# A sixteen-batch transformer kernel: the loop's jump ahead of the batch barrier, six norms in halves, constants multiplied at more places

## The chip, the cores and the metric

The kernel runs on one core of a Trainium2 chip. That core has TensorE (PE in the profile: matmuls, with PEld for its weight loads), VectorE (DVE), ScalarE (ACT), GpSimd (POOL) and SyncE (SP), which here issues every DMA. The metric is the device time of one execution in microseconds, smaller is better.

## The reference

An input `x` of 16 batches, 512 tokens each and 128 wide, goes through four residual stages; per batch and with everything in float32:

```python
xn = layernorm(x); x = x + attn0(xn) + ffn0(xn)   # covariance attention; causal attention, then rms norm and a mixture of 4 experts
xn = layernorm(x); x = x + attn1(xn) + ffn1(xn)   # attention with position slopes; gelu, layernorm, ternary weights
xn = layernorm(x); x = x + attn2(xn) + ffn2(xn)   # state-space scan of 16 states; rms norm, attention, 8 experts of which 1 is taken
xn = layernorm(x); x = x + attn3(xn) + ffn3(xn)   # layernorm, differential attention over heads; three +-1 layers
# layernorm: (x - mean) / sqrt(var + eps);   rms norm: x / sqrt(mean(x * x) + eps) * weight
```

The batches are independent of each other.

## The kernel before

All weights stay on the chip. One batch at a time is worked on, transposed: 128 features on the partitions, 512 tokens along the free dimension. Every engine has its own program, a loop `Fori(0, NB)` over the 16 batches, written out by hand and joined by semaphores. `did` counts an instruction up on its engine's semaphore and gives it a name, `wait_for` waits for a name (`v_` VectorE, `a_` ScalarE, `p_` TensorE, `g_` GpSimd), `own` waits for all of the engine's own work so far.

**Order of a batch.** (1) The attentions `l0` and `f0` in one stream, then `v_f0_x1`, rms norm `r2`, router and experts, ending in `v_l0_x`. (2) Layernorm `n1`, the projections of `l1` and the feed-forward `f1`, attention `l1`, ending in `v_l1_x`. (3) Layernorm `n2`, rms norm `r3`, projections of `f2` and of the scan, attention `f2` with the first states of the scan, gate, rms norm `r4`, the eight experts beside the other states, ending in `v_m2_x`. (4) Layernorms `n3` and `n4`, head attention, `n5`, and the head of the next batch (its first norm, projections and splits, called with the tag `next`), ending in `v_out`, the transposes `p_store` (L937), ScalarE's copy `a_store` (L1804) and SP's store (L420).

**The barrier between batches.** Behind its last instruction each compute engine counts `batch_ended` up and waits for `batch_begun` at `b + 2`, still at the loop's end; then comes the loop's jump back. SP issues the gathers of the next batch's `l0` (24 DMAs of 64 KB, L341, then 12 of 16 KB in `variances`, L347 and L348, counted on `gathered_a`) and the store, then waits for 23 counts, clears the 23 semaphores (L444), counts `batch_begun` up and goes on with the next input (L351). Each wait instruction takes two of the waits.

**An attention** (`attend`). Two passes run in one TensorE stream. The first pass (`first`, a front) puts scores into a ring of two pairs of banks, from which VectorE takes one maximum for each of 32 fronts of an attention (L993). After every eight of them `peak` transposes the maxima, VectorE copies them (L1004), GpSimd splits them and SP places them. The second pass runs 7 pairs of fronts behind (`LAG`): a lap is four `second` tiles with four exponentials of ScalarE (L1537), and the mixing of the lap before. An attention has 16 laps; in the last 7 laps of a stream no fronts are left, and in `f2` `spread_beside` is called in them, twice a lap.

**A norm.** For a layernorm TensorE multiplies by a matrix of 1/128 (the mean), VectorE subtracts, ScalarE squares, TensorE multiplies again (the variance), ScalarE takes Ln and Exp(-0.5 .), VectorE multiplies. An rms norm starts at the square. Each step waits for the whole of the step before. A float32 matmul stands as two matmul records. `idle(bank, n)` issues n bf16 matmuls of constants (L466) into a bank that nobody reads; with `spare` a norm has 5 of them behind the mean and 7 behind the variance.

## Time and profile before

| | |
|---|---|
| median of 3 runs | 9563.55 us (9562.04 to 9564.07) |
| the profiled execution | 9569.32 us, its span 9567.5 us |
| mean granted TensorE clock | 0.850 of full speed |
| PE busy | 7222.8 us, 75% of the span |
| DVE busy | 5641.6 us, 59% |
| ACT busy | 4109.8 us, 43% |
| POOL busy | 2018.0 us, 21% |

The time is that of sixteen batches in a row with a few us of set-up ahead of them (the first matmul of the loop stands at 100.9 us). Busy is the sum of an engine's instructions, so no engine is busy all the time: within a batch the work is a chain that changes its engine at nearly every step. The granted clock is a mean over stretches at 2.4 GHz (1.00) and at 1.2 GHz (0.50).

### The profile page before, as it was taken

Reading aid. Unit: us, or ns where it says so; the run is one execution under the profiler, and the core shown is the slowest. Engines: PE = TensorE matmul, PEld = TensorE weight load, DVE = VectorE, ACT = ScalarE, POOL = GpSimd, SP = SyncE. Lnnn points to the kernel's source line nnn. Section 1 sums busy time; section 2 is a strip of 40 time slices with the busy share of each in tenths; the row PEclk is TensorE's granted clock in tenths of the full one; section 3 lists DMA queues with packets and bytes.
Section 4 is the critical chain, followed back from the end, with each engine's and each line's share of the span. In section 5 each row is a group of like instructions: output and inputs, shape, how many; then the busy total and the mean of one; then the engine's idle time right before and its main releaser. Section 6 shows DMA issues by size and latency. Waiting matters only on the chain. (4 is left out here: it accounts for less than half of the span.)

```text
span 9567.5 us, 126140 instructions
## 1 busy us (share of the span) xinstructions
PE 7222.8 (75%) x50004; PEld 3223.8 (34%) x50004; DVE 5641.6 (59%) x7138; ACT 4109.8 (43%) x7525; POOL 2018.0 (21%) x2182
## 2 busy tenths in 40 slices
PE   5778777787777877778777777777777777777777
PEld 2333333333333333333333333233332333333333
DVE  4574665746657465573755747557375573755647
ACT  3434444344443444444444444454344543445434
POOL 1131211302113031130311303112031120312203
PEclk9888887888888888788897888888888888888888
DMA  2110011000111001110010100101101011010110
GB/s 57 15 25 10 16 18 23 17 10 16 18 23 17 9 16 22 20 17 9 16 25 17 17 12 13 25 17 18 15 11 24 17 18 15 12 22 17 18 14 18
DMA packets 154615, 172.31 MB, mean 18 GB/s; under 512 B 27992, under 2 KB 151064, under 8 KB 151416
## 3 DMA queue, kind: packets, MB, share of 16 engines
q1 hardware_dynamic: 153976, 163.55, 9.5%
q8 instruction: 430, 7.05, 0.3%
q14 instruction: 209, 1.71, 0.1%
HBM read 47.42 MB, written 4.19 MB: 5 GB/s over the span
## 5 line engine op out<-in xcount | busy, mean ns | idle before, releaser
L1537 ACT ACTIVATE B<-psum 128x512 f32<-128x512 f32 (+3 forms) x4096 | 1873.1, 519 | 1992.8 <-PE psum L549 730.7
L993 DVE TENSOR_REDUCE neg_maxes<-psum 128x2 f32<-128x1024 f32 (+3 forms) x2048 | 1996.2, 1021 | 991.0 <-PE psum L504 400.1
L454 PE MATMUL psum<-B,wall 128*128 128x512 f32 (+2 forms) x4072 | 1664.8, 555 | 843.3 <-POOL B L1946 322.6
L454 PEld LDWEIGHTS psum<-B,wall 128*128 128x128 f32 (+1 forms) x4072 | 737.1, 231 | 1495.5 <-issue 548.5
L566 PE MATMUL psum<-B,V 128*18 128x512 f32 (+3 forms) x8192 | 1019.7, 573 | 22.7 <-ACT B L1537 22.7
L1906 POOL TENSOR_TENSOR B<-B 128x512 f32<-128x512 f32 x512 | 644.7, 1267 | 974.9 <-DVE B L1314 974.9
L1860 POOL CAST peak_parts<-peakT 16x128 bf16<-16x128 f32 x256 | 71.5, 279 | 3513.4 <-DVE peakT L1004 3513.4
L539 PE MATMUL psum<-Q,K 51*128 51x512 bf16 (+3 forms) x2048 | 533.0, 331 | 94.1 <-ACT B L1537 61.2
L454 PE MATMUL psum<-B,Q 128*128 128x512 f32 x1024 | 547.2, 661 | 43.5 <-DVE wT L1360 43.5
L501 PE MATMUL psum<-K,Q 48*128 48x128 bf16 (+3 forms) x2048 | 433.4, 340 | 179.5 <-DVE neg_maxes L993 88.0
L498 PE MATMUL psum<-K,Q 57*128 57x512 bf16 x1024 | 285.6, 516 | 264.5 <-issue 132.0
L983 DVE TENSOR_TENSOR B<-B 128x512 f32<-128x512 f32 x128 | 88.2, 689 | 664.4 <-ACT B L1550 664.4
L541 PE MATMUL psum<-masks 64*128 64x64 bf16 x4096 | 401.4, 200 | 0.0
L1717 ACT ACTIVATE B<-psum,wall 128x512 f32<-128x512 f32 x256 | 175.5, 686 | 497.2 <-PE psum L454 497.2
L549 PE MATMUL psum<-B,masks 64*128 64x64 bf16 x6144 | 372.6, 199 | 0.0
L541 PEld LDWEIGHTS psum<-masks 64*128 64x128 bf16 x4096 | 337.5, 102 | 76.9 <-issue 32.2
L539 PEld LDWEIGHTS psum<-Q,K 51*128 51x128 bf16 x2048 | 171.1, 95 | 554.3 <-ACT B L1537 356.0
L537 PE MATMUL psum<-Q,K 57*128 57x512 bf16 x1024 | 336.5, 422 | 27.6 <-DMA K<-B 19.9
L549 PEld LDWEIGHTS psum<-B,masks 64*128 64x128 bf16 x6144 | 324.2, 102 | 80.8 <-issue 15.3
L454 PE MATMUL psum<-hT,wall 128*128 128x512 f32 x544 | 294.8, 688 | 73.7 <-DVE hT L954 35.6
L511 PE MATMUL psum<-K,Q 48*128 48x512 bf16 (+3 forms) x1024 | 234.2, 394 | 142.7 <-DMA K<-kp 132.9
L504 PE MATMUL psum<-masks 64*128 64x64 bf16 x4096 | 333.7, 205 | 0.0
(338 smaller groups left out, 12457.5 us busy)
## 6 DMA issues: line engine op xcount, KB each, us to landing
Q<-qp SPq DMA_DIRECT2D x588, 64.0 KB
K<-kp SPq DMA_DIRECT2D x588, 64.0 KB
Q<-in_w SPq DMA_DIRECT2D x16, 2048.0 KB, 8.5
Q<-B SPq DMA_DIRECT2D x192, 64.0 KB
Q<-peak_parts SPq DMA_DIRECT2D x768, 4.0 KB
K<-B SPq DMA_DIRECT2D x96, 64.0 KB
K<-pair SPq DMA_DIRECT2D x96, 64.0 KB
N<-in_x SPq DMA_DIRECT2D x17, 256.0 KB, 4.5
```

The lines of the kernel that those rows point to most:

```text
L454: return te.matmul(dst, lhsT, rhs, start=first, stop=last)
L498: ins = te.matmul(bank(half), *both(half, EXTRA_ROWS, slice(0, T)), start=True, stop=True)
L501: te.matmul(bank(half)[:, 0:w + P], *both(half, DATA_ROWS, slice(0, w + P)), start=True, stop=False)
L504: ins = te.matmul(bank(half)[:, w + HALF * s:w + HALF * s + HALF], half_set(CAUSAL_T, half, s), eye_set(half), start=False, stop=s == 1)
L537: ins = te.matmul(bank, *both(EXTRA_ROWS, slice(0, T)), start=True, stop=True)
L539: te.matmul(bank[:, lo:T], *both(PEAK_ROWS, slice(lo, T)), start=True, stop=False)
L541: ins = te.matmul(bank[:, lo + HALF * s:lo + HALF * s + HALF], half_set(CAUSAL, half, s), eye_set(half), start=False, stop=s == 1)
L549: ins = te.matmul(bank[:, lo + HALF * s:lo + HALF * s + HALF], half_set(BEHIND_S, half, s), slope_set(half, i, part), start=False, stop=pa ...
L566: ins = te.matmul(O[QUAD * j:QUAD * j + 2 * HROWS, lo:T], weights_of(name, kt, g * GROUP + j), prob[:, u % 2, j, lo:T], start=False, stop= ...
L993: v.tensor_reduce(neg_maxes[:, :].rearrange("p (g f x) -> p g f x", g=GROUPS, f=2)[:, g, :, k], ring(n)[:, :, 0:w], AX.X, ALU.max, negate= ...
L1537: fn(prob[:, u % 2, j, lo:T], second_bank(m)[:, lo:T], ACT.Exp).then_inc(exped, 1)
L1906: tt(ys[j], ys[j], states[n % 2][j], ALU.add).then_inc(summed, 1)
```

## The change

1. **Barrier.** Each compute engine's wait for `batch_begun` moves from the end of the loop's body to its start, with `b + 1` in place of `b + 2`, so that the loop's jump comes ahead of it. Each counts a new semaphore, `batch_taken`, up behind it; nobody waits for it. SP checks and clears 16 of the 23 semaphores between the gathers and `variances` of the next `l0`, behind a wait for four names of the last stage; 7 stay behind the store.
2. **Norms.** `r2`, `n1`, `n2`, `r3`, `n3` and `n4` run in two halves of 256 tokens. Every step is issued once for each half and waits for that half alone; the halves' means and variances go to different banks. `r3` and `n4` start from each half of the norm ahead of them. What follows a pair of halves waits for both. `spare` now puts 2 behind the means and 5 behind the variances; `r2` (before: 7 behind its variance) has 5, and `n3` writes its `spare` into another bank.
3. **Constants.** `idle(4, 24)` behind `p_f1_var` and ahead of the wait for `l1`; `idle(3, 5)` behind a wait for the last maximum but one in an `attend` that has a `tail`, which is `f2` alone; `idle(3, 2)` in each of the 14 calls of `spread_beside`.

```diff
+        both_halves = (slice(0, T // 2), slice(T // 2, T))
...
                 gather("l0", range(NSLOT), "next")
-                variances("next")
-                wait_for(sp, "a_store")
-                sp.dma_start(out[bass.ds(b, 1), :, :].rearrange("o (k p) c -> p (o k) c", p=P), tok[:, :, :]).then_inc(stored, 16)
-
-                sp.wait_ge(x_loaded, 16)
+
+                wait_for(sp, "v_a3_ss", "p_a3_w0", "a_a3_oo", "g_a3_w0")
                 sp.wait_ge(late_loaded, 16)
-                sp.wait_ge(batch_ended, 4)
                 if counts:
-                    sp.wait_ge(vec_done, counts["v_total"])
...
                     sp.wait_ge(gathered_b, gat[1].n)
...
+                for s in (gathered_b, *peaks_placed, late_loaded, scored, peaked, scored_t, exped, mixed, spread, decayed, driven, scanned, summed):
+                    sp.sem_clear(s)
+                variances("next")
+                wait_for(sp, "a_store")
+                sp.dma_start(out[bass.ds(b, 1), :, :].rearrange("o (k p) c -> p (o k) c", p=P), tok[:, :, :]).then_inc(stored, 16)
+
+                sp.wait_ge(x_loaded, 16)
+                sp.wait_ge(batch_ended, 4)
+                if counts:
+                    sp.wait_ge(vec_done, counts["v_total"])
...
+                    sp.wait_ge(gathered_a, gat[0].n)
+                for s in (vec_done, act_done, pe_done, pool_done, gathered_a, x_loaded, batch_ended):
                     sp.sem_clear(s)
                 sp.sem_inc(batch_begun, 1)
...
+            def half_norm(tag, src, means, variances, ready, mean="mean128", spare=None):
+
+                if means:
+                    wait_for(te, ready)
+                    for half, c in enumerate(both_halves):
+                        did(mm(means[half][:, c], W(mean), src[:, c]), f"p_{tag}_mean{half}")
+                    if spare:
+                        idle(spare, 2)
+                for half, c in enumerate(both_halves):
+                    wait_for(te, f"a_{tag}_sq{half}")
+                    did(mm(variances[half][:, c], W(mean), B[:, 18, c]), f"p_{tag}_var{half}")
+                if spare:
+                    idle(spare, 5)
...
+                if tail:
+                    te.wait_ge(peaked, ring_entries[0] - 1)
+                    idle(3, 5)
                 peak(*fronts[-1][0:2])
...
-            te.wait_ge(batch_begun, 1)
 
             with te.Fori(0, NB) as b:
+                te.wait_ge(batch_begun, b + 1)
+                te.sem_inc(batch_taken, 1)
                 attend(["l0", "f0"])
...
-                norm("r2", None, None, ps[1], None, center=False, spare=3)
+                half_norm("r2", None, None, (ps[1], ps[2]), None, spare=3)
...
-                norm("n1", xT[:], ps[0], ps[1], "v_l0_x", spare=4)
+                half_norm("n1", xT, (ps[0], ps[2]), (ps[1], ps[3]), "v_l0_x", spare=4)
...
                 did(ins, "p_f1_var")
+                idle(4, 24)
                 wait_for(te, "g_l1_eye", "v_f1_x")
                 attend(["l1"])
...
-                wait_for(te, "v_n2")
-                norm("r3", None, None, ps[7], None, center=False)
+                half_norm("n2", xT, (ps[0], ps[2]), (ps[1], ps[3]), "v_l1_x", spare=4)
+                half_norm("r3", None, None, (ps[7], ps[4]), None)
                 wait_for(te, "v_r3")
...
                         spread_state(0)
+                    idle(3, 2)
...
-                norm("n3", xT[:], ps[0], ps[1], "v_m2_x", spare=2)
+                half_norm("n3", xT, (ps[0], ps[2]), (ps[1], ps[3]), "v_m2_x", spare=4)
...
-                wait_for(te, "v_n3")
-                did(mm(ps[0][:], W("mean128"), xn[:]), "p_n4_mean")
+                for half, c in enumerate(both_halves):
+                    wait_for(te, f"v_n3_{half}")
+                    did(mm((ps[0], ps[6])[half][:, c], W("mean128"), xn[:, c]), f"p_n4_mean{half}")
                 dense3(0, lambda k: xn[:], 1, 2, (2, 3))
-                norm("n4", None, None, ps[1], None, center=False)
+                half_norm("n4", None, None, (ps[1], ps[7]), None)
...
                 te.sem_inc(batch_ended, 1)
-                te.wait_ge(batch_begun, b + 2)
...
+            def half_norm(tag, src, out_, means, gain=None, shift=None):
+
+                own()
+                for half, c in enumerate(both_halves):
+                    wait_for(v, f"p_{tag}_mean{half}")
+                    did(tt(B[:, 17, c], src[:, c], means[half][:, c], ALU.subtract), f"v_{tag}_c{half}")
+                half_norm_end(tag, out_, B[:, 17, :], gain=gain, shift=shift)
...
+            def half_rstd(tag, variances, eps, dst=B[:, 19, :]):
+                for half, c in enumerate(both_halves):
+                    wait_for(sc, f"p_{tag}_var{half}")
+                    did(fn(dst[:, c], variances[half][:, c], ACT.Ln, bias=W(eps)), f"a_{tag}_ln{half}")
+                for half, c in enumerate(both_halves):
+                    wait_for(sc, f"a_{tag}_ln{half}")
+                    did(fn(dst[:, c], dst[:, c], ACT.Exp, scale=-0.5), f"a_{tag}_rstd{half}")
+
+            def half_norm(tag, variances, eps, src=B[:, 17, :], ready=None):
+                own()
+                for half, c in enumerate(both_halves):
+                    wait_for(sc, ready(half) if ready else f"v_{tag}_c{half}")
+                    did(fn(B[:, 18, c], src[:, c], ACT.Square), f"a_{tag}_sq{half}")
+                half_rstd(tag, variances, eps)
```

`half_norm_end` on VectorE multiplies each half once its `a_..._rstd` is there; `n4`'s shift follows, again in halves. The barrier's lines on VectorE, ScalarE and GpSimd are changed as TensorE's are.

## Rows read from the trace of the kernel before

**Rows 1.** One line's instructions (L1804, one a batch): ns min/median/max, first and last start.

```profile
L1804 ACT ACTIVATE tok<-psum x16: 597/597/597, 681.1 to 9562.2; 128x512 f32<-128x512 f32 x16
```

**Rows 2.** Timeline over a batch's end: start us, us, what, idle before and its releaser.

```profile
2461.58 0.51 SPq L348 DMA_DIRECT2D K<-B  x1
...
2465.16 0.66 PE L937 MATMUL psum<-wall,xT 128*128 128x128 f32 x4 [0.49 <-DVE xT L1491]
...
2471.39 0.40 SPq L351 DMA_DIRECT2D N<-in_x  x1
...
2474.79 0.61 PE L498 MATMUL psum<-K,Q 57*128 57x512 bf16 x2 [8.98 <-issue]
```

**Rows 3.** Single lines: TensorE's jump at the loop's end (L701), SP's clears (L444).

```profile
L701 PEldq COMPARE_BRANCH  x16: 83/3880/4272, 684.4 to 9567.1; - x16
...
L444 SPq EVENT_SEMAPHORE_RANGE_CLEAR  x368: 25/30/35, 683.0 to 9566.9; - x184
```

**Rows 4.** SP's waits over the whole span: us in total, times, longest us.

```profile
SPq L437 <- DMA K<-B: 22.8, 15, 1.7
```

**Rows 5.** Timeline of the layernorm `n1` in the fifth batch.

```profile
2621.83 0.69 DVE L1230 TENSOR_TENSOR xT<-xT,x 128x512 f32<-128x512 f32 x1
...
2623.74 0.69 DVE L963 TENSOR_TENSOR B<-xT,psum 128x512 f32<-128x512 f32 x1 [1.22 <-PE psum L454]
2624.46 0.63 ACT L1513 ACTIVATE B<-B 128x512 f32<-128x512 f32 x1 [10.57 <-DVE B L963]
...
2626.31 0.69 ACT L1506 ACTIVATE B<-psum,wall 128x512 f32<-128x512 f32 x1 [1.22 <-PE psum L454]
...
2627.69 0.69 DVE L952 TENSOR_TENSOR xn<-B 128x512 f32<-128x512 f32 x1 [3.26 <-ACT B L1508]
```

**Rows 6.** Groups of instructions by line and form, those of 256 columns: busy us, mean ns.

```profile
L1537 ACT ACTIVATE B<-psum 128x256 f32<-128x256 f32 x512 | 170.7, 384 | 77.8 <-PE psum L541 77.3
...
L1440 DVE TENSOR_TENSOR pair<-pair,psum 128x256 f32<-128x256 f32 x64 | 26.9, 421 | 2.2
```

**Rows 7.** Timelines: first and last instruction of `r2`, of `n2` with `r3`, of `n3` with `n4`.

```profile
2585.18 0.75 DVE L1160 SCALAR_TENSOR_TENSOR x<-psum,wall,N 128x512 f32<-128x512 f32 x1 [2.08 <-PE psum L454]
...
2589.20 0.75 DVE L954 SCALAR_TENSOR_TENSOR hT<-x,wall,B 128x512 f32<-128x512 f32 x1 [3.27 <-ACT B L1508]
...
2745.99 0.75 DVE L1261 SCALAR_TENSOR_TENSOR xT<-psum,wall,xT 128x512 f32<-128x512 f32 x1 [3.64 <-PE psum L454]
...
2755.93 0.75 DVE L954 SCALAR_TENSOR_TENSOR hT<-xn,wall,B 128x512 f32<-128x512 f32 x1 [3.32 <-ACT B L1508]
...
2943.41 0.75 DVE L1379 SCALAR_TENSOR_TENSOR xT<-psum,wall,xT 128x512 f32<-128x512 f32 x1 [2.82 <-PE psum L454]
...
2951.04 1.88 PE L454 MATMUL psum<-xn,w 128*128 128x512 f32 x4
...
2955.98 0.49 DVE L957 TENSOR_SCALAR hT<-hT,wall 128x512 f32<-128x512 f32 x1
```

**Rows 8.** Timeline at the start of attention `l1`, TensorE.

```profile
2662.72 0.61 PE L511 MATMUL psum<-K,Q 48*128 48x512 bf16 x2 [7.51 <-DMA K<-kp]
```

**Rows 9.** Windows, exponentials of L1537 alone: us, ACT busy (count), granted clock, DMA share, GB/s.

```profile
2680.40:2691.77 11.37, 5.06 (x9) 0.54 0.01 3
6227.71:6239.09 11.38, 6.83 (x13) 0.87 0.01 3
...
2562.50:2566.83 4.33, 3.09 (x10) 1.00 0.01 3
2835.70:2840.03 4.33, 1.71 (x4) 0.50 0.03 7
```

**Rows 10.** VectorE's timeline from the last maximum of `f0`, fifth and eighth batch.

```profile
2560.45 1.23 DVE L993 TENSOR_REDUCE neg_maxes<-psum 128x2 f32<-128x1024 f32 x1 [0.22 <-PE psum L504]
...
4324.77 1.23 DVE L993 TENSOR_REDUCE neg_maxes<-psum 128x2 f32<-128x1024 f32 x1 [0.22 <-PE psum L504]
...
4359.71 0.75 DVE L1160 SCALAR_TENSOR_TENSOR x<-psum,wall,N 128x512 f32<-128x512 f32 x1 [2.08 <-PE psum L454]
```

More of the change, by code:

```diff
@@ L957, in norm_end, with half_norm_end @@
                     did(v.tensor_scalar(out_, out_, shift, None, ALU.add), f"v_{tag}")
+            def half_norm_end(tag, out_, src, rstd=B[:, 19, :], gain=None, shift=None):
+                for half, c in enumerate(both_halves):
+                    wait_for(v, f"a_{tag}_rstd{half}")
+                    name = f"v_{tag}_s{half}" if shift is not None else f"v_{tag}_{half}"
+                    if gain is None:
+                        did(tt(out_[:, c], src[:, c], rstd[:, c], ALU.mult), name)
+                    else:
+                        did(v.scalar_tensor_tensor(out_[:, c], src[:, c], gain, rstd[:, c], ALU.mult, ALU.mult), name)
+                if shift is not None:
+                    for half, c in enumerate(both_halves):
+                        wait_for(v, f"v_{tag}_s{half}")
+                        did(v.tensor_scalar(out_[:, c], out_[:, c], shift, None, ALU.add), f"v_{tag}_{half}")
+                vec.steps[f"v_{tag}"] = vec.n
+            def half_norm(tag, src, out_, means, gain=None, shift=None):
[4 more added lines that the diff above has]
+                half_norm_end(tag, out_, B[:, 17, :], gain=gain, shift=shift)
             def norm(tag, src, out_, mean, gain=None, shift=None):
@@ L1261, in _ @@
                 did(v.scalar_tensor_tensor(xT[:], ps[0][:], W("a1_bo"), xT[:], ALU.add, ALU.add), "v_l1_x")
-                norm("n2", xT[:], xn[:], ps[0])
-                norm_end("r3", hT[:], xn[:], gain=W("f2_ln1"))
+                half_norm("n2", xT, xn, (ps[0], ps[2]))
+                half_norm_end("r3", hT, xn, gain=W("f2_ln1"))
                 rotate("f2", "k", (5, 6), 1.0, k2, ("f2_bk", "f2_bkr"), after="p_f2_kr")
@@ L1379, in _ @@
                 did(v.scalar_tensor_tensor(xT[:], ps[1][:], W("a2_bout"), xT[:], ALU.add, ALU.add), "v_m2_x")
-                norm("n3", xT[:], xn[:], ps[0])
-                norm("n4", xn[:], hT[:], ps[0], gain=W("a3_g1"), shift=W("a3_b1"))
+                half_norm("n3", xT, xn, (ps[0], ps[2]))
+                half_norm("n4", xn, hT, (ps[0], ps[6]), gain=W("a3_g1"), shift=W("a3_b1"))
                 wait_for(v, "a_a3_q")
@@ L1629, in _ @@
             sc.sem_inc(batch_ended, 1)
-            sc.wait_ge(batch_begun, 1)
             with sc.Fori(0, NB) as b:
+                sc.wait_ge(batch_begun, b + 1)
+                sc.sem_inc(batch_taken, 1)
                 attend(["l0", "f0"])
-                norm("r2", ps[1], "eps_l0", src=x1[:], ready="v_f0_x1")
+                half_norm("r2", (ps[1], ps[2]), "eps_l0", x1, lambda half: "v_f0_x1")
                 wait_for(sc, "v_m0_l")
```

38 lines of the change are left out of this document (17 added, 21 removed).

## Prediction

> **What bounds the kernel now.** I began with the page's busy shares: no engine is the bound, PE at 75% included, so a time is saved only where it shortens the chain that hands the batch from engine to engine. Then one line that runs once a batch [rows 1]: its starts lie (9562.2 - 681.1) / 15 = 592.1 us apart, so 1 us taken out of a batch is 16 us, or 0.17%, of the whole. Within 0.2% a measurement of this kernel tells nothing from no change, and that is about 1.2 us a batch.
>
> Then the timeline over a batch's end [rows 2]. TensorE's last matmul ends at 2465.82, its next starts at 2474.79, and in these 8.97 us no engine computes anything but ScalarE's copy of the result. "issue" as the releaser means that TensorE waited for nothing that the profile shows; the single lines say what it was [rows 3]: the jump at the loop's end holds TensorE for 3.88 us (median of 16), and it starts only when SP has cleared 23 semaphores (368 clears in 16 batches). SP's input load behind it stands at 2471.39. SP itself was held at L437 for 22.8 us in 15 batches, 1.5 us each, by a DMA into K [rows 4]: the last landing of the next batch's gathers, whose last issue was at 2461.58.
>
> Next the norms, as timelines [rows 5, 7], and last the granted clock with the laps that it slows [rows 9, 10].
>
> **The barrier.** What is removed from the stretch: SP's 16 clears and some 6 wait instructions behind the last landing. A clear takes 0.03 us and they begin every 0.057 us or so (23 between 683.0 in [rows 3] and the jump's 684.4), so the 16 are 0.9 us, and the waits about 0.4 us. What is moved: TensorE's jump, from behind the signal to behind its own last matmul. It would end at 2465.82 + 0.1 + 3.88 = 2469.8. SP's signal comes some 0.7 us ahead of its load, at 2470.7 now, and at 2470.7 - 1.3 = 2469.4 after the edit. But SP's 16 checks and clears now stand ahead of the 12 small gathers, 1.5 us on the queue; those gathers were issued without a pause behind the large ones, so they are all issued 1.5 us later, and the store behind them is not (it waits for ScalarE's copy, which follows 2465.82). If the last landing is late by as much, the signal is at 2470.9; if the DMA engines are what is behind (2461.58 + 0.5 to 2469 is 7 us for 16 KB), it is not late at all. So the first matmul stands between 2470.0 and 2471.2; I take 2470.5, that is 4.3 us off each of the 15 passages between batches, 64 us, and 1 us at the end of the span. Bounds: 3.6 and 4.8 us, 54 and 72 us. The jumps of the other three engines lie ahead of TensorE's in the same way, and the extra `batch_taken` is one count. Queued behind SP's new wait for four names are only the small gathers, and those names are done before the copies that the large gathers need.
>
> The Trainium skill, "Advanced Engine Details and Errata", section Control Flow Timing, puts a compare-and-branch at about 108 ns; its page "Runtime: NRT & Kernel Launch", section Instruction fetch mechanics, says that a taken branch to a target outside the two pages at hand stalls for a fetch. The row is with the second. By the first, moving the jump would give back 0.1 us and the passage only SP's part.
>
> **The norms.** From [rows 5]: n1 runs from 2622.52 (end of L1230) to 2628.38, 5.86 us. From an operand's end to the start of its consumer behind TensorE it takes 1.22 us, of which the two passes of 512 columns are 2 x 0.43 (four passes in 1.88 with an end of 0.59, [rows 7]); with 256 columns the passes are half, so 0.79, and the second half follows 0.43 behind. VectorE's 0.69 becomes 0.42 by the 256-column row, ScalarE's 0.63 becomes about 0.42 (the row has 0.38, read from PSUM) and its Ln 0.47 [rows 6]. In sequence, from 0: subtractions 0.79 to 1.21 and 1.22 to 1.64; squares to 1.66 and 2.09; Ln from 2.45 and 2.88, to 3.35; Exp, queued behind both, to 3.6 and 3.9; products to 4.1 and 4.4. Saved: 5.86 - 4.4 = 1.5 us.
>
> The others in the same manner [rows 7]. r2 takes 4.02 us (2585.93 to 2589.95): 0.7 less. n2 with r3 takes 9.94 (2746.74 to 2756.68): n2 saves 1.5 and r3 starts from the first half, 2.5 in all. n3 with n4 takes 12.31 (2944.16 to 2956.47): the same, less what four passes of a dense layer (1.88 us) between n4's mean and variance now hold back, and with the shift in halves, 2.6. Together 7.3 us a batch, 117 us. All four are on the chain: what follows (router, projections, K and Q) waits for the norm and for nothing later. Bounds: if the first half's lead is lost at half of the steps, 58 us; if every second half were free, 9 us a batch, 143 us. Were no steps to overlap, each on VectorE would cost 0.42 + 0.42 - 0.69 = 0.15 more, but nothing queued makes them do so.
>
> **24 constants ahead of l1.** Here TensorE idles 7.51 us until the gathers of `l1` have landed, then begins [rows 8]. A constant matmul in bf16 takes half of a float32 pass of 0.43 us, so 0.22 at 2.4 GHz (an estimate), 24 take 5.2 us, inside the 7.5. At 1.2 GHz they would take 10.3 and hold `l1` up by 2.8 us. What they may give: in the fifth batch the clock is at 0.54 for the first laps of `l1` and 9 exponentials fit into 11.37 us; in the eleventh it is at 0.87 and 13 fit [rows 9]. The four more are one lap, at 11.38 / 13 = 0.88 us each 3.5 us, and less at the pace of undisturbed laps. I take 2.7 us a batch, 43 us; bounds 45 us slower and 60 us faster.
>
> **Constants in f2.** Behind the fronts the clock falls: in the tenth lap of `f2` it is 0.50, and 4 exponentials take 4.33 us; the same stretch of `f0` at 1.00 has 10 [rows 9], so a lap is about 2.1 us longer than it would be. The 28 constants cost 0.9 us of TensorE a lap, between tiles that wait for ScalarE; ScalarE is busy 3.09 of 4.33 us in `f0`, so not all of it is covered, and I set 0.5 us a batch against it. The five ahead of the last `peak` (1.1 us) lie beside the last maximum, which takes 1.23 us [rows 10]. Net 1.6 us, 26 us. Bounds: 55 us faster, and, if the clock stays down, 33 constants of 0.43 us, 14.2 us a batch.
>
> **The sum.** 117 + 64 + 1 + 43 + 26 = 251 us off the profiled execution's 9569.3 is 9318. That execution stands 5.8 us above the median of the runs, so the forecast is 9312 us.
>
> **Rivals.**
>
> *The jump isn't hidden.* TensorE may fetch only once it is released, or the fetch may be paid again behind the wait. For it: the profile shows the stall only in one place and doesn't say what is fetched. Against it: it lies in the jump itself, whatever follows. Then the passage saves SP's 1.3 us, 20 us instead of 64: 9356 us. This is also the time by the rule on compare-and-branch.
>
> *The constants don't hold the clock.* It falls in `l1`'s fronts, which leave TensorE waiting for VectorE, or in f2's laps all the same but no laps get longer: 69 us less saved, 9381 us.
>
> *Halves give half.* The second halves queue behind the first on each engine: 9371 us.
>
> *More than the sum.* In the eighth batch the clock is down behind the last maximum of `f0`, which makes that tail 4360.46 - 4324.77 = 35.7 us long, against 2585.93 - 2560.45 = 25.5 in the fifth [rows 7, 10]. Where it falls differs between batches that issue the same instructions, and every start time now moves. If it spares the tails that it hits now, some 3 us a batch more: about 9255 us; if it hits more, the reverse.
>
> *Slower.* The constants run at 1.2 GHz: at `l1` they hold TensorE 2.8 us too long, and in f2's last laps, where TensorE sets the pace at that clock, they add 14.2 us. That is 17 us a batch, 272 us, against the 182 of norms and barrier: 9563.5 + 90 = 9654 us. It decides from some 11 us a batch on, that is when it happens in two batches of three. For it: the clock is down at both places now. Against it: dense work is what brings it back (0.87 in the eleventh batch once laps run).
>
> **How the numbers follow.** The sum as it stands, with its own range of 9250 to 9370: 0.57. The constants gain nothing: 0.13. The jump isn't hidden: 0.10. Halves give half: 0.07. More than the sum, below 9250: 0.10. Slower: 0.02; within 0.2% of now: 0.01. The range reaches from the more-than-the-sum case to past the rivals that gain less: 9225 to 9405. Faster by over 0.2%: 0.97.
>
> **What would show it.** TensorE's gap over a batch's end down from 9.0 to some 4.7 us, its jump begun before SP's signal. n1 near 4.4 us and n2 with r3 near 7.4. In `l1`'s first laps a clock near 1.00 and 13 exponentials or more in 11.4 us; in the tenth lap of `f2` 1.00. What would make it wrong: a lower clock in the fronts or laps, or a wait for the gathers that takes the place of the chain.

## The result, and the profile after

The changed kernel takes 9437.6 us (median of 4 runs, 9431.6 to 9467.3) beside 9562.9 for the kernel before on the same chip: ratio 0.9875, 95% interval 0.9854 to 0.9896. Five more rounds on another chip gave 0.9875 again, with the same interval. That is 1.25% faster, some 125 us, and half of the 251 us that were forecast. The forecast of 9312 and its range of 9225 to 9405 both missed.

The profiled execution of the changed kernel took 9436.4 us, with a span of 9434.6 us (9567.5 before) and a mean granted clock of 0.857 (0.850). The one line that runs once a batch, beside [rows 1]:

```profile
L1866 ACT ACTIVATE tok<-psum x16: 597/597/597, 673.3 to 9430.3; 128x512 f32<-128x512 f32 x16
```

Its starts lie (9430.3 - 673.3) / 15 = 583.8 us apart, 8.3 us less a batch than before; 15.9 were forecast. The jump and SP's wait, beside [rows 3, 4]:

```profile
L724 PEldq COMPARE_BRANCH  x16: 79/3594/4047, 672.8 to 9429.8; - x16
...
SPq L449 <- DMA K<-B: 43.0, 15, 4.3
```

The jump takes as long as it did, but it now starts at 9429.8, half a microsecond ahead of the copy at 9430.3, where it stood 4.9 us behind the copy before (9567.1 and 9562.2). SP waits for the last landing 43.0 us in 15 batches instead of 22.8. Two passages between batches show what that means; the first stands behind the fifth batch, the second behind the eighth:

```profile
3013.86 0.51 SPq L351 DMA_DIRECT2D K<-B  x1
3014.10 0.42 PEld L964 LDWEIGHTS psum<-wall,xT 128*128 128x128 f32 x4 [0.98 <-DVE xT L1540]
3014.10 0.66 PE L964 MATMUL psum<-wall,xT 128*128 128x128 f32 x4 [0.49 <-DVE xT L1540]
3014.79 0.60 ACT L1866 ACTIVATE tok<-psum 128x512 f32<-128x512 f32 x1 [6.02 <-PE psum L964]
...
3020.97 1.03 PE L519 MATMUL psum<-K,Q 57*128 57x512 bf16 x4 [6.22 <-SPq L451]
...
4765.02 0.50 SPq L351 DMA_DIRECT2D K<-B  x1
...
4771.35 0.84 PE L519 MATMUL psum<-K,Q 57*128 57x512 bf16 x4 [3.63 <-SPq L451]
```

TensorE sat idle for 6.22 and 3.63 us, with SP's clear as releaser, where it was 8.98 with "issue" [rows 2]. Over the 15 passages this gap is 4.84 us on average instead of 8.80: 6.0 to 6.2 in seven of them, 3.6 to 3.9 in eight. The last small gather was issued at 2461.58, 3.6 us ahead of TensorE's last matmul, before; it is issued at 3013.86, 0.24 ahead, now. So in the fifth batch the gather is what is late. In the eighth the stage ahead of the passage was itself 1.7 us longer at a lower clock, and the gather had landed earlier against it. The windows from n5's subtraction to the copy, fifth and eighth batch. Columns here and below: window, its length, busy us (instructions) of TensorE's matmuls, its weight loads, VectorE, ScalarE and GpSimd, then granted clock, DMA share, GB/s.

```profile
2997.45:3014.79 17.34, 12.10 (x32) 4.83 (x31) 11.53 (x15) 8.77 (x15) 3.93 (x4) 1.00 0.55 65
4748.72:4767.76 19.04, 13.79 (x32) 5.42 (x31) 11.53 (x14) 8.77 (x16) 3.93 (x4) 0.91 0.51 64
```

This stretch is 17.3 us in every batch before, and 19.0 now in seven of the eight ahead of a short gap (17.3 in the first).

n1 in the fifth batch, beside [rows 5]:

```profile
2589.53 0.69 DVE L1279 TENSOR_TENSOR xT<-xT,x 128x512 f32<-128x512 f32 x1
...
2591.08 0.78 DVE L1004 TENSOR_TENSOR B<-xT,psum 128x256 f32<-128x256 f32 x2 [0.86 <-PE psum L461]
...
2591.60 0.72 ACT L1576 ACTIVATE B<-B 128x256 f32<-128x256 f32 x2 [10.01 <-DVE B L1004]
2592.07 0.73 PEld L461 LDWEIGHTS psum<-B,wall 128*128 128x128 f32 x4 [0.72 <-ACT B L1576]
...
2594.05 0.76 DVE L990 TENSOR_TENSOR xn<-B 128x256 f32<-128x256 f32 x2 [2.18 <-ACT B L1570]
```

From 2590.22 to 2594.81 it takes 4.59 us where it took 5.86; a line with x2 holds both halves. Squares begin while the second subtraction runs. From the end of its operand to the end of its last product, mean of the last 15 batches, r2 takes 3.42 us instead of 4.01, n1 4.59 instead of 5.86, n2 with r3 8.87 instead of 10.17, and n3 with n4 10.27 instead of 12.31. That is 0.6, 1.3, 1.3 and 2.0 us, 5.2 a batch. n2 with r3, in the fifth and in the eighth batch:

```profile
2712.97:2721.98 9.01, 6.25 (x18) 3.92 (x19) 2.49 (x7) 4.62 (x12) 0.21 (x2) 0.79 0.00 0
4465.64:4473.31 7.67, 4.85 (x18) 2.71 (x19) 2.42 (x6) 4.47 (x12) 0.21 (x2) 1.00 0.00 0
```

Further windows of the fifth batch. They are, in order: the stretch ahead of l1's first maximum, with the 24 constants; l1's fronts; its laps 1 to 3; f2's last seven laps; the tail from f0's last maximum to `v_f0_x1`. The last row is that tail in the eighth batch.

```profile
2626.14:2629.85 3.71, 2.97 (x34) 1.39 (x34) 0.01 (x1) 0.00 (x0) 0.00 (x0) 1.00 0.19 22
2629.85:2646.48 16.63, 12.47 (x215) 8.00 (x213) 15.79 (x15) 0.00 (x0) 1.39 (x4) 0.55 0.01 3
2646.48:2659.81 13.33, 13.29 (x215) 8.47 (x213) 7.00 (x8) 6.87 (x13) 1.39 (x4) 0.67 0.01 3
...
2799.34:2820.53 21.19, 20.07 (x170) 7.42 (x173) 17.41 (x21) 14.86 (x38) 11.75 (x13) 1.00 0.01 2
...
2528.45:2554.22 25.77, 19.95 (x163) 7.81 (x163) 3.01 (x6) 12.59 (x33) 4.99 (x6) 0.93 0.04 9
...
4269.84:4304.31 34.47, 29.98 (x163) 10.47 (x163) 3.01 (x5) 12.85 (x33) 4.99 (x6) 0.55 0.03 7
```

And the two stretches that answer to [rows 9], exponentials alone:

```profile
2646.48:2657.86 11.38, 5.78 (x11) 0.61 0.01 3
2799.34:2802.95 3.61, 1.89 (x5) 1.00 0.01 2
```

The reader is to see three things. The clock is at 1.00 while the constants run (first window) and is lost in the fronts right behind them (0.55; in the kernel before it is 0.50 there). In f2 it stays at 1.00 through the last seven laps, and TensorE is then busy for 20.07 of 21.19 us. And f0's tail, which no edit touches, has 25.77 us in one batch and 34.47 in another, at 0.93 and 0.55.

**Where the time went.** Means over the last 15 batches of one execution of each kernel, us, each between the starts or ends of the same named instructions. "Alone" are the kernels below that make one part of the change only. A second profiled execution of the changed kernel (`x_after`, on another chip) has 117.7 us for l0/f0, 85.1 for l1 and 69.0 for f2, so a row can differ by 1.3 us between executions.

| stretch | before | after | difference | forecast | barrier alone | norms alone |
|---|---|---|---|---|---|---|
| n5's subtraction to the first maximum of the next l0 (head and passage) | 26.77 | 23.64 | -3.1 | -4.3 | 21.85 | 28.40 |
| l0/f0: first maximum to `v_f0_x1` | 113.40 | 116.36 | +3.0 | 0 | 115.51 | 114.93 |
| to `v_l0_x` (r2) | 36.58 | 36.00 | -0.6 | -0.7 | 36.59 | 35.99 |
| to l1's first maximum (n1) | 41.45 | 39.82 | -1.6 | -1.5 | 41.46 | 40.20 |
| l1 to `v_l1_x` | 84.93 | 84.42 | -0.5 | -2.7 | 85.30 | 85.40 |
| to f2's first maximum (n2, r3) | 51.20 | 47.98 | -3.2 | -2.5 | 51.59 | 46.90 |
| f2 to its gate | 67.83 | 68.94 | +1.1 | -1.6 | 69.03 | 69.66 |
| to `v_m2_x` | 78.52 | 78.27 | -0.3 | 0 | 76.80 | 77.31 |
| to the head attention's statistics (n3, n4) | 78.57 | 76.52 | -2.0 | -2.6 | 78.57 | 76.53 |
| to n5's subtraction | 12.81 | 11.85 | -1.0 | 0 | 12.42 | 11.79 |
| sum | 592.07 | 583.80 | -8.3 | -15.9 | 589.13 | 587.09 |

The four stretches with norms are 7.5 us shorter (7.3 forecast), but only 5.2 of that lies in the norms. Of the other 2.3, 1.9 lie between r3's last product and f2's first maximum, which no edit touches: 39.1 us instead of 41.0, at a clock of 0.78 instead of 0.72 (norms alone 38.8, barrier alone 41.0). The fifth batch, before and after:

```profile
2756.68:2797.89 41.21, 21.34 (x52) 8.22 (x52) 22.48 (x35) 14.84 (x19) 4.47 (x4) 0.71 0.27 38
...
2721.98:2761.51 39.53, 19.14 (x52) 7.45 (x52) 22.47 (x35) 14.84 (x19) 4.47 (x4) 0.78 0.28 40
```

The last 0.4 lie behind n1, and only in kernels with the 24 constants (the stretch is 39.8 to 39.9 us in them, 40.1 to 40.2 in those with halved norms and without the 24). The barrier is there for three quarters. In f2 and l1 next to nothing of the constants' gain shows, and l0/f0 lost 3.0.

### The profile page after: what moved, and what is told of

Read it like the earlier page. It is cut to its first block and busy times, and to the rows that moved or that the text cites. A ratio compares the mean times of both kernels' runs of the same rounds, so it can differ in the third digit from the quotient of the medians.

```text
span 9434.6 us, 128268 instructions
## 1 busy us (share of the span) xinstructions
PE 7355.3 (78%) x50772; PEld 3341.1 (35%) x50964; DVE 5658.5 (60%) x7314; ACT 4141.2 (44%) x7813; POOL 2018.3 (21%) x2182
## 5 line engine op out<-in xcount | busy, mean ns | idle before, releaser
L461 PE MATMUL psum<-B,wall 128*128 128x512 f32 (+3 forms) x4264 | 1672.1, 540 | 812.9 <-POOL B L2008 314.5
L461 PEld LDWEIGHTS psum<-B,wall 128*128 128x128 f32 (+1 forms) x4264 | 790.6, 233 | 1482.8 <-issue 563.7
L473 PE MATMUL psum<-masks 128*128 128x512 bf16 x1632 | 431.1, 382 | 19.2 <-issue 13.2
L461 PE MATMUL psum<-B,w 128*128 128x512 f32 x640 | 307.8, 639 | 40.2 <-ACT B L1817 40.2
```

Source lines behind the costliest of these rows:

```text
L461: return te.matmul(dst, lhsT, rhs, start=first, stop=last)
L473: te.matmul(ps[bank][:], masks[:, 0:P], pick_state_wide, start=True, stop=True)
```

## The experiments

All times are medians of 4 to 7 runs; the kernel before was run beside each, and its median moved from 9562.9 to 9588.2 us from chip to chip, so kernels of different groups are compared by their ratio to it. An interval is 0.2% to 0.3% wide to either side, 15 to 30 us. The expectations' times up to the three kernels with one more edit each (`a_f0tail`, `a_f2one`, `a_fronts`) reckon with a chip on which the kernel before takes 9563.

**Parts of the change taken away.** From the changed kernel, the constants in f2 (`a_nof2`), those ahead of l1 (`a_nol1`), and both (`a_noconst`):

```diff
-                idle(4, 24)
...
-                if tail:
-                    te.wait_ge(peaked, ring_entries[0] - 1)
-                    idle(3, 5)
...
-                    idle(3, 2)
```

> The changed kernel without its constants in attention f2 (the 5 ahead of the last peak and the 28 beside the laps); all else stays. Theory A (the constants stand on the chain): the fourteen laps' worth of work they delay comes back, f2 from its last maximum to its gate gets 0.8 us shorter a batch although the clock falls again in the tenth lap (that lap back from 3.6 to 4.3 us, the later laps 0.4 to 1.9 us shorter each), some 1.1 us a batch or 18 us in all: near 9420 us. Theory B (as predicted: they hold the clock and are covered): 26 us slower, near 9464 us. Either may be hidden by a third thing, the places where the clock falls in the other attentions, which may move by 3 us a batch either way; the stage's own length in the trace tells A from B whatever the total does.

> The changed kernel without the 24 constants ahead of attention l1. Theory A (they only put off the fall of the clock, which comes in l1's fronts 5.3 us behind v_f1_x, and it returns no earlier than some laps later): the first two laps of l1 stay at 3.7 and 6.4 to 7.3 us, the stage is the same within 1 us a batch, total within 16 us of 9437. Theory B (as predicted): 2.7 us a batch slower, near 9481 us.

> The changed kernel without any of the three new groups of constants: barrier and norms alone. Theory A: between 9405 and 9440 us, as f2 gains and l1 stays. Theory B (as predicted): 69 us slower, near 9506 us.

Measured: 9447.5 us, 0.9868 (0.9837 to 0.9899); 9442.3 us, 0.9846 (0.9818 to 0.9873); 9466.2 us, 0.9871 (0.9850 to 0.9891). The changed kernel has 0.9875. None of the three differs from it by more than the intervals. By the ratios the three come to 9437, 9416 and 9439 us: theory A's side for the second and third (though l1 itself is 1.4 us longer in `a_nol1`, where theory A allows 1), and halfway for the first. The stage's own length, which was to decide, is on theory B's side for `a_nof2` (70.3 us to the gate beside 68.9), but the other kernels with halved norms and without f2's constants have 69.2 to 69.7. The laps show why. In the fifth batch, without constants, the last seven take longer than with them, at a clock of 0.65,

```profile
2807.95:2830.51 22.56, 19.43 (x145) 6.73 (x144) 18.02 (x21) 14.62 (x38) 12.60 (x14) 0.65 0.01 2
```

but in the kernel before the same laps took 19.85 us at 0.86, less than the 21.19 with constants at 1.00:

```profile
2835.74:2855.59 19.85, 15.54 (x145) 5.83 (x144) 15.99 (x20) 14.47 (x37) 11.12 (x12) 0.86 0.01 2
...
1056.71:1079.29 22.58, 19.44 (x145) 6.71 (x144) 18.02 (x21) 14.62 (x38) 12.58 (x14) 0.65 0.01 2
```

The last line is the second batch of the kernel before: it has the long laps too. Without constants these laps take either 19.6 to 19.9 us or 22.4 to 22.6, batch by batch; with two constants in each place they take 21.19 always. The kernel before has the long ones in 1 of its last 15 batches, the six kernels without f2's constants and with another start or other norms in 4 to 11. Their means are 20.4 to 21.8 us, on either side of 21.19. From f2's first maximum to `v_m2_x` the kernels with two constants in each place take 146.6 to 147.2 us, those six 145.8 to 147.4. So the constants put one length in the place of two, between them, and gain nothing on average.

To settle it, the changed kernel and the one without any of the constants ran once more on one chip, five rounds each:

> The changed kernel itself, on one chip with the kernel without its constants. Theory A (the constants save about 2 us a batch, by the stages of the profiles): 30 us below the kernel without them. Rival B (nothing: the difference was one of chips): the two within 10 us.

> The changed kernel without its three groups of constants, once more. Theory A: 30 us above the changed kernel of the same call. Rival B: within 10 us of it.

Measured: 0.9875 (0.9854 to 0.9896) and 0.9874 (0.9852 to 0.9896); 9460.2 and 9451.5 us. Rival B: the three groups of constants together bring nothing that can be measured, where 69 us were forecast. The profiled stages allow the 24 a little: with halved norms and with them l1 takes 84.4 to 85.1 us and without them 84.5 to 85.8, which with the 0.4 behind n1 is about 1 us a batch, 16 us, too small for these intervals.

**One part alone.** The kernel before with the barrier's edits only (`b_barrier`), and with the norms' only (`b_norms`):

> The kernel before with the barrier's edit alone. By the sum: TensorE's gap between batches 4.0 to 4.3 us shorter in 15 batches, 60 to 65 us, near 9500 us, if the stretches at the low clock in l0 and f0 stay where they are. Rival: an earlier start of the batch moves the falls of the clock into f0's tail, which in the changed kernel is 1.9 us a batch longer than before and its fronts 1.1 us: then only 15 to 20 us are gained, near 9545 us.

> The kernel before with the six norms in halves alone: the end of a batch and its barrier as before, none of the new constants ahead of l1 and f2. Theory A (the terms add, on the chain): the stages v_f1_x to l1's first maximum and before it 1.6 us shorter, v_l1_x to f2's first maximum 3.2 shorter, m2_x to a3_ss 2.05 shorter, n5 stage up to 1 shorter, together 7.3 to 7.9 us a batch, 117 to 126 us, 9437 to 9446 us; the three other changed stages as before. Theory B (what the shortened work gives is taken back by lower clock stretches that move with it, as the 3 us a batch in l0/f0 of the changed kernel seem to be): the norm stages shorter by the same, but f0's tail 1.5 to 2 us longer a batch and f2's maxima 1 to 3 longer, 9480 to 9500 us. Rival C: halves cost on other engines what they save, under 50 us gained.

Measured: 9524.2 us, 0.9928 (0.9902 to 0.9953), which is 69 us, and 9486.8 us, 0.9903 (0.9887 to 0.9920), 93 us (77 to 108). In the table the barrier alone takes 4.9 us out of head and passage, more than the 4.3 forecast; TensorE's gap is 3.9 us in the mean. With the norms added it takes less. In the seven batches with the long gap the end of the batch comes earlier, but the gathers don't: the first of a batch's large ones starts 23.9 us ahead of TensorE's last matmul (2990.17 to 3014.10 in the changed kernel) instead of 25.6 (2439.52 to 2465.16), so the last small one is now waited for. SP waited for it 29.6 us in all with the barrier alone,

```profile
SPq L447 <- DMA K<-B: 29.6, 15, 2.2
```

and 43.0 in the changed kernel. In seven others, and in 13 of 15 with the norms alone, the 1.7 us that a lower clock adds to the stretch ahead (19.0 instead of 17.3) take the gain instead. Why the clock is lower there with halved norms is open.

For the norms neither theory is clean: the four stretches with norms became 8.2 us a batch shorter, and l0/f0, l1, f2 and the head together became 5.5 longer as theory B has it, with 2.2 saved in other places. The norms themselves, measured as above, became 5.9 us shorter a batch, which is 95 us and near the 93 measured; the 2.3 behind r3 and the losses elsewhere nearly cancel.

**Does the start of a batch decide where the clock is low?** The kernel before with 16 more clears on SP's queue behind the end of each batch (`b_delay`):

```diff
+                for s in (vec_done, act_done, pe_done, pool_done) * 4:
+                    sp.sem_clear(s)
```

> The kernel before with 16 more semaphore clears on SP's queue behind the end of each batch, some 0.9 us of delay by the spacing of its clears, and nothing else. Theory A (each term is on the chain and the rest of the batch stays what it is): 15 batches times 0.9 us, 14 us slower than before, f0's tail still 26.8 us on average. Theory B (where low clock falls depends on when a batch starts, and before's batches stood well for it): the start longer by 0.9, and f0's tail 28 to 29 us as in all six kernels with other starts, l1 and the out stage changed too by up to a microsecond, 35 to 55 us slower than before.

Measured: 9610.3 us (7 runs), 1.0027 (1.0003 to 1.0050), 30 us slower. The start is 0.89 us later, as computed; the period grew by 1.85 us. f0's tail has its shortest value, 24.3 us, in 7 of the last 15 batches of the kernel before, in 1 of 15 here, and in none with the barrier alone, the norms alone or the change. But its mean is 27.0 us here beside 26.8 before, as theory A has it, and not the 28 to 29 of theory B: with the delay alone the tail is not what gets longer. l0/f0 together are 1.0 us longer, and f2 to its gate 1.3, as with the barrier or the norms alone; l1 and the stretch to `v_m2_x` are 0.5 and 0.7 shorter. By these two executions a delay that computes nothing costs twice its length, but A has 14 us, B at least 35, and the interval (3 to 48 us) reaches both. That another start changes in which batches the clock is low is seen; whether it explains the 3.0 us of l0/f0 is not settled, and 1.9 of them lie in the tail, of which the delay shows 0.2.

**f0's tail filled** (`a_f0tail`): the changed kernel with one product of constants, twice a lap, in the last seven laps of l0/f0; a `tail` brings the five products ahead of the last maxima with it.

```diff
-                attend(["l0", "f0"])
+                attend(["l0", "f0"], tail=lambda t, c: idle(3, 1))
```

> The changed kernel with a product of constants in each of the last laps of l0/f0 as well and five ahead of that stream's last maxima. In the changed kernel the clock falls about 88 us behind the start of that stream and the stretch from f0's last maximum to f0_x takes 28.7 us on average (25.8 to 34.5) where 24.25 is the shortest seen. Theory A (it is the low clock that makes it long and constants keep it off): 25 to 26 us in every batch, 40 to 55 us gained, 9385 to 9400 us. Rival B (the products lie on the chain there): the clock stays high but each lap is longer by its product, the stretch 27 to 29 us, 9430 to 9445 us. Rival C: the clock falls all the same and the products are paid at the low clock, 30 us or more, over 9450 us.

Measured: 9390.3 us, 0.9802 (0.9786 to 0.9819). The tail takes 26.02 us in each of the 15 batches, at full clock, the eighth included:

```profile
2510.03:2536.05 26.02, 22.58 (x177) 9.12 (x177) 3.01 (x5) 13.44 (x33) 4.99 (x6) 1.00 0.04 9
4254.14:4280.16 26.02, 22.59 (x177) 9.12 (x177) 3.01 (x5) 13.44 (x33) 4.99 (x6) 1.00 0.04 9
```

Theory A. The fillers are paid too (24.25 us was possible without any), but 26.02 always is less than a mean of 28.7. The period, from one batch's copy to the next, fell by 3.9 us.

**Fewer constants in f2** (`a_f2one`): `idle(3, 1)` instead of `idle(3, 2)` in `spread_beside`.

> The changed kernel with one column product of the constants instead of two in each lap of f2. Theory A (the two constants are on the chain of f2's laps, which is why its maxima take 36.97 us although the clock stays high): if one holds the clock too, the maxima and the stage behind them are together 1.5 to 2 us a batch shorter, 9405 to 9415 us. Theory B (it is the clock alone that counts): with one the clock falls in f2 as without any, 44.75 to 47.5 us for the laps instead of 46.05, so 9437 to 9448 us, as the kernel without f2's constants.

Measured: 9419.3 us, 0.9842 (0.9824 to 0.9860). The last seven laps take 20.56 us at 0.92 instead of 21.19 at 1.00, and the stage with them 0.7 us less a batch; the rest of the 1.6 us in the period lies in other stages. Over 15 batches the seven laps take 20.4 us on average, so in them less filler is faster although the clock is lower: part of theory A. For the whole kernel the intervals of the two ratios touch, so the total leaves it open.

**Constants behind the fronts** (`a_fronts`): the changed kernel with one product of constants, into bank 4, behind each of the 14 fronts that stand ahead of the first lap in l0 and in l1 ("four columns sets" in the expectation stands for this one product).

```diff
-                        front(0)
-                        front(1)
+                        for c in range(2):
+                            front(c)
+                            if name in ('l0', 'l1'):
+                                idle(4, 1)
```

> The changed kernel with four columns sets of constants behind each of the 14 fronts at the start of l0 and of l1, where the clock falls at 5.3 us behind v_f1_x in l1 in spite of the 24 constants ahead of it. Theory A (the fronts leave TensorE idle enough that the clock falls in them, wherever constants stood before them; filling them keeps it): no low clock in laps 0 to 2 of l1, whose 3.66 and 6.4 to 7.3 us become 3.4 and 4.7, 4 to 6 us a batch there and up to 2 in l0, 9330 to 9400 us. Rival B (the front's products wait for TensorE and each constant lengthens them): fronts 1 to 3 us longer in both streams, gain cancelled, 9430 to 9460 us. Rival C: the clock falls all the same, above 9460 us.

Measured: 9348.5 us, 0.9763 (0.9742 to 0.9784), 1.1% faster than the changed kernel. The same three windows of the fifth batch, then the stretch of exponentials:

```profile
2601.51:2605.58 4.07, 2.96 (x26) 1.31 (x24) 0.00 (x0) 0.00 (x0) 0.00 (x0) 1.00 0.22 24
2605.58:2621.58 16.00, 12.69 (x237) 6.96 (x237) 15.51 (x15) 0.00 (x0) 1.39 (x4) 1.00 0.01 3
2621.58:2631.62 10.04, 9.48 (x214) 6.27 (x210) 6.99 (x8) 6.62 (x12) 1.40 (x4) 1.00 0.02 4
...
2621.58:2632.96 11.38, 7.89 (x15) 1.00 0.02 4
```

The clock stays at 1.00 through fronts and laps; the first three laps take 10.04 us instead of 13.33, with 15 exponentials in 11.38 us where the change has 11 and before had 9 [rows 9]. l1's maxima take 47.4 us a batch instead of 52.9. The fronts themselves are no longer for the 14 products, since VectorE, 15.51 of 16.00 us busy, sets their pace. (The counts of matmuls can miss a few per cent: 237 beside 215 are more than 14 apart.) This is what the forecast meant the 24 constants to do. In l0 the same products do not do it: the clock of its fronts is 0.57 in the mean instead of 0.50, in the fifth batch 0.50, and l0/f0 takes 117.0 us beside 116.4. All of the gain is l1's.

```profile
2409.70:2426.07 16.37, 15.87 (x46) 3.13 (x46) 15.84 (x15) 0.00 (x1) 1.39 (x4) 0.50 0.27 58
```

Then the same without the 24 (`f_nol1`):

> The kernel with constants behind the fronts, without the 24 constants ahead of l1. Theory A (the place of the constants decides: behind the fronts they hold the clock by themselves, and the 24 ahead of l1 bring nothing): within 10 us of the 9348.5 us with them. Rival B (the 24 keep the clock up over the wait ahead of l1, and the fronts' constants only continue that; without the 24 the clock is low when the fronts begin): fronts and first laps of l1 3 to 5 us longer, 9400 to 9430 us.

Measured: 9332.7 us, 0.9735 (0.9719 to 0.9751). The clock is low ahead of l1 and comes back inside its fronts:

```profile
2609.15:2613.37 4.22, 1.04 (x15) 0.65 (x15) 0.00 (x1) 0.00 (x0) 0.00 (x0) 0.71 0.18 21
2613.37:2630.12 16.75, 14.38 (x237) 7.64 (x237) 15.81 (x15) 0.00 (x1) 1.39 (x4) 0.87 0.01 3
2630.12:2640.15 10.03, 9.47 (x214) 6.27 (x208) 6.98 (x8) 6.62 (x12) 1.39 (x4) 1.00 0.02 4
```

The laps are the same 10.03 us. The total is 16 us below the 9348.5, more than the 10 that theory A allows, but away from the rival's 9400 to 9430. So the rival falls: the place of the constants decides, and the 24 are not needed.

**Combined.** `c_comb` is the changed kernel with the edits of `a_f0tail`, `a_f2one` and `a_fronts`; `c_no24` drops the 24 constants from it.

> The changed kernel with three edits together: constants behind the 14 fronts of l0 and l1, constants in l0/f0's last laps, and one instead of two in f2's laps. Alone they gave 9348.5, 9390.3 and 9419.3 us beside 9437.6 of the changed kernel, that is 89, 47 and 18 us. Theory A (each holds the clock in a stretch of its own, so they add): 154 us, 9283 us. Rival B (what one holds, the next stretch loses, as the norms' gain seemed to go): 9320 to 9350 us, no better than the best of them.

> The combined kernel without the 24 constants ahead of l1. Theory A (once the fronts' own constants hold the clock, the 24 bring nothing): within 15 us of the combined kernel's 9276.5 us, as the kernel with constants behind its fronts came to 9332.7 without them and 9348.5 with them. Rival B (they spare l1's fronts a low stretch that the lone pair of runs hid): 1 to 3 us a batch slower, 9295 to 9325 us.

Measured: 9276.5 us, 0.9682 (0.9666 to 0.9698), and 9286.3 us, 0.9699 (0.9677 to 0.9722). Theory A in both. The three edits add: the period fell by 3.9, 1.6 and 5.7 us for each alone, that is 11.2, and 11.0 in the combined kernel, whose mean clock is 0.895. It is 3.2% faster than the kernel before and 2.0% faster than the changed one by the two ratios; without the 24 constants it is the same within the intervals.

**Where fillers stop paying.** The combined kernel with constants in l1's last laps too (`c_combl1`), and behind f2's fronts (`c_f2fronts`):

> The combined kernel with a product of constants in each of the last laps of l1 too, and five ahead of its last maxima. Low clock stands there at 80.4 to 87.3 us behind v_f1_x in most batches, and the stage from l1's last maximum to l1_x is 31.8 us on average where 30.5 is the shortest. Theory A (clock alone): 1.0 to 1.3 us a batch, 16 to 21 us below the combined kernel. Rival B (l1's last laps wait for TensorE): each product is paid, 0 to 15 us above the combined kernel.

> The combined kernel with a product of constants behind f2's first 14 fronts too, where the clock is low from 4 to 5 us ahead of f2's first maximum to 20 to 22 us behind it. Theory A (fronts leave TensorE idle enough to lose the clock, and one product behind each keeps it, as in l1): f2's maxima 34 to 35.5 us instead of 37.1 and its first laps shorter, 1.5 to 4 us a batch, 9215 to 9255 us. Rival B (f2's fronts wait for TensorE, which does the state's products beside them): no gain or 5 to 20 us slower than the combined kernel's 9276.5.

Measured: 9313.3 us, 0.9716 (0.9700 to 0.9732), and 9313.1 us, 0.9727 (0.9705 to 0.9749), both slower than the combined kernel. l1's last seven laps, without and with them:

```profile
2626.23:2648.18 21.95, 20.89 (x266) 9.91 (x264) 0.69 (x1) 15.78 (x30) 1.25 (x4) 0.93 0.01 2
...
2640.84:2665.73 24.89, 24.57 (x281) 11.76 (x280) 0.69 (x1) 16.96 (x30) 1.24 (x4) 1.00 0.01 2
```

TensorE is busy 20.89 of 21.95 us there already, so the fillers lengthen the laps although the clock is higher (24.9 us in all of the last 15 batches beside 20.4 to 21.9). And f2's fronts, without and with:

```profile
2704.94:2717.91 12.97, 7.85 (x83) 3.77 (x85) 10.54 (x15) 0.00 (x1) 1.39 (x4) 0.50 0.01 2
...
2715.20:2729.90 14.70, 13.76 (x95) 5.01 (x97) 10.93 (x15) 0.00 (x1) 1.40 (x4) 0.50 0.01 2
```

Here the fillers ran at 0.50 from first to last, TensorE's busy time went from 7.85 to 13.76 us and the fronts became 1.7 us longer, without the clock coming back. Rival B in both cases, and both cost about 37 us, more than it had (up to 15, and 5 to 20). Why the clock did not come back here, and did in l1's fronts in `f_nol1`, is open.

## Why the prediction was wrong, step by step

**The barrier: the mechanism right, the gap nearly as forecast, head and passage short by a quarter.** The jump is hidden (it starts ahead of the copy), so the rival that it isn't falls. SP's checks and clears did delay the small gathers (from 3006.09, the end of the last large one, to 3007.70: 1.6 us beside 1.5 forecast). The barrier alone gave 4.9 us. TensorE's gap went from 8.80 to 4.84 us in the mean, 4.0 of the 4.3 forecast. What the sum left out is that the norms' edits shorten the way to the same end while the gathers keep their time: "if the last landing is late by as much" was weighed for 1.5 us, and in the fifth batch it was 3.3 (3.6 ahead of the last matmul before, 0.24 now). And the stretch from n5 to the batch's last matmul, put at nothing, is 0.8 us longer in the mean, by a lower clock in 7 of 15 batches. The gain in head and passage was 3.1. The Trainium skill, "Runtime: NRT & Kernel Launch", section Instruction fetch mechanics, says that a taken branch to a target outside the two pages at hand stalls until that page is fetched. The row agrees: the jump still takes 3594 ns (median), now that the engine stands at a wait next.

**The norms: the mechanism right, the size too large, and luck in the total.** The halves overlap as forecast, but they save 5.2 us a batch (5.9 with the norms alone) and not 7.3: 0.6, 1.3, 1.3 and 2.0 for 0.7, 1.5, 2.5 and 2.6. For n1 the forecast's own working has a slip: it has the two Exp done 0.25 and 0.55 us behind the last Ln, where its ScalarE figure is 0.42 each and the trace has 0.71 for both; with 0.42 its sequence ends near 4.7 us, and 4.59 was measured. n2 with r3 saves 2.3 us where the clock stays up (7.67 beside 9.94), but it took 8.87 in the mean, as the clock is lower in most batches. That the four stretches are 7.5 us shorter all the same, near the forecast, comes from 1.9 us behind r3 and 0.4 behind n1 that the forecast had no term for.

**The 24 constants ahead of l1: the step that failed is "what they may give".** The trace of before had the clock low in l1's first laps, and the sum took it that constants ahead of the fronts would still count behind them; that the clock falls in the fronts stood among the rivals, at 0.13. Between the two lie 16.6 us in which TensorE waits for VectorE's maxima, and the clock falls inside them: 0.55 in the fronts, 11 exponentials for the 13 forecast. Over 15 batches l1's first three laps, from their first exponential to the end of their twelfth, did not get shorter at all (14.3 us beside 14.1). l1 as a whole gave 0.5 us a batch instead of 2.7, and the kernel without the constants in its second run (`x_noconst`, 84.5 us) gave as much. The constants cost nothing either: they lie in the wait for the gathers, as forecast.

**The constants in f2: the step that failed is the comparison with f0.** The clock is at 1.00 in the tenth lap, as forecast. That lap became 0.7 us shorter (4.33 to 3.61), not 2.1, because f2's laps carry the products of the states and the fillers, and TensorE has no idle time left to win: 20.07 of 21.19 us. The comparison's number was unsure too: the row has four exponentials in 4.33 us against ten, which makes 2.6 us for a lap and not 2.1, and f0's are shorter (0.31 us each against 0.43). And the laps behind the tenth, in which the clock had come back by itself before, became longer: 21.19 us for seven instead of 20.0 in the mean. The forecast priced the cover by ScalarE's busy time; what set the pace was TensorE. The 1.1 us that the stage to the gate lost are not the constants' price, though: without them it is 69.0 to 70.3 us in the six other kernels, beside 68.9 with them and 67.8 before. The kernel before had the short laps in 14 of 15 batches, those six in 4 to 11.

**The stretch that nobody touched.** "If it hits more, the reverse" was written beside the more-than-the-sum rival and got neither a chance nor a price of its own. It is what happened: l0/f0 are 3.0 us a batch longer. f0's tail was at its best in 7 of 15 batches before and in none in the changed kernel. Every kernel here without fillers in the tail has this stretch longer than the one trace of before, even the one that only delays the start (1.0 us), and fillers in the tail alone brought it back from 116.4 to 113.9; so it is the clock. Why the change brings the low clock into it more often is open. Two cases came together: constants that gain nothing (69 us) and low clock that hits more (3.0 x 16 = 48 us). 9312 + 69 + 48 = 9429, near the 9437.6 measured, and in part by luck, as the norms' 2.1 us too few and the 2.3 us gained beside them cancel in it. The forecast gave the first 0.13, the second nothing, and never added them.

The shortfall, 15.9 - 8.3 = 7.6 us a batch: l0/f0 3.0, f2 2.7, l1 2.2, head and passage 1.2, less 1.2 gained in stretches that were put at nothing and 0.2 in the stretches with norms; the rest is rounding.

## What to carry to other kernels

Fillers that are to hold TensorE's clock are worth trying in the gaps where it falls, not ahead of them: the same product that brought nothing measurable in front of l1's 14 fronts brought 1.1% between them. It is not a rule: between the fronts of l0 and f2 they left the clock low. First read in a window's row whether TensorE has idle time there; where it is busy for 95% of a stretch, a filler lengthens it. And price the stretches that a change doesn't touch: where such stretches differ from batch to batch, the trace before is one draw of them, and it may be a good one. Measure a shortened step by its own ends, too: the stretch around it can give a number near the forecast for another reason.

## What the runs showed of the hardware beyond that

The same instructions of f0's tail take 24.25 to 34.5 us, with the granted clock (1.00 to 0.55 in the windows), and which of these a batch gets differs between batches and between executions of one kernel. f2's last seven laps without fillers know two lengths only, 19.6 to 19.9 us and 22.4 to 22.6. A delay of 0.9 us a batch cost 1.85 by one pair of executions, with an interval that reaches from 3 to 48 us for the whole. The clock fell in l1's fronts though TensorE's instructions cover 12.5 of 16.6 us there (at 0.55, where each takes longer), and stayed up with 14 products more, 12.7 of 16.0 at 1.00: so busy time in such a row says little about whether the clock will hold. The Trainium skill, "TensorE: Matmul & The Clock Gate", section A second HAM failure mode: psum-queue depth-cycling, tells of a kernel in which frequent short idles of TensorE between groups of matmuls make its clock go up and down. l1's rows agree: groups of matmuls with short waits for VectorE between them, the clock at 0.55, and at 1.00 with the waits filled. f2's rows don't show it: with the waits filled the clock stayed at 0.50.
